# Attention opening: two of the eight projection chunks moved behind the first stacks, and half of the chunks moved to other PSUM banks

**Trace summary.** One profiled execution on the slowest core, in us unless ns is written; L12 is line 12 of the kernel. 1 busy time (PEld: TensorE's weight loads), 2 busy tenths in 40 slices (PEclk: granted clock), 3 DMA queues, 4 the chain that ended last, 5 costly groups with the idle time before them and its releaser, 6 DMA issues. The chain is left out here.

```text
span 2194.2 us, 32403 instructions
## 1 busy us (share of the span) xinstructions
PE 2069.0 (94%) x10968; PEld 1617.7 (74%) x10968; DVE 1680.6 (77%) x2864; ACT 1441.9 (66%) x2823; POOL 1165.0 (53%) x976
## 2 busy tenths in 40 slices
PE   8899896899999999999999999999999999999868
PEld 4566575687778788777887788778777777787655
DVE  4777584878887888788778877886788688868766
ACT  2566524777777777867776778677867776768631
POOL 3554240556556565565565656564656565646531
PEclk9999997999999999999999999999999999999979
DMA  4000011312131212221322122212121221121111
GB/s 163 1 0 0 1 54 40 93 68 87 39 100 58 91 45 91 78 82 38 102 73 73 63 77 73 73 64 80 70 79 56 85 90 62 49 87 58 39 37 39
DMA packets 72194, 140.28 MB, mean 64 GB/s; under 512 B 34449, under 2 KB 35473, under 8 KB 67826
## 3 DMA queue, kind: packets, MB, share of 16 engines
q1 hardware_dynamic: 72050, 138.44, 19.1%
HBM read 134.74 MB, written 3.67 MB: 63 GB/s over the span
## 5 line engine op out<-in xcount | busy, mean ns | idle before, releaser
L92 PE MATMUL p_mix<-x_high,w_x 128*128 128x512 f32 x1024 | 382.3, 435 | 8.9 <-DVE conv L764 7.5
L92 PE MATMUL p_out<-w_out,yT 128*128 128x512 f32 x1536 | 379.7, 396 | 8.0 <-DVE yT L1513 5.8
L1696 POOL TENSOR_TENSOR wq_t<-wq_t,cb 128x1024 f32<-128x1024 f32 x128 | 331.7, 2592 | 79.1 <-DVE cb L1570 73.2
L764 DVE SCALAR_TENSOR_TENSOR conv<-p_mix,unit_small,conv 128x511 f32<-128x511 f32 (+2 forms) x384 | 286.8, 747 | 75.8 <-ACT conv L744 66.8
L92 PEld LDWEIGHTS p_out<-w_out,yT 128*128 128x128 f32 x1536 | 288.7, 190 | 74.3 <-DVE yT L1513 10.1
L92 PE MATMUL p_gate<-w_gate,x_high 128*128 128x512 f32 x1024 | 327.5, 401 | 0.2 <-ACT silu_gate L1406 0.2
L1398 ACT ACTIVATE wq_t<-wq_t,minus_cum 128x128 f32<-128x128 f32 x1024 | 313.9, 389 | 1.4
L92 PEld LDWEIGHTS p_mix<-x_high,w_x 128*128 128x128 f32 x1024 | 194.1, 190 | 71.4 <-issue 22.2
L1335 PEld LDWEIGHTS p_intra<-x_dt,wq_t 128*128 128x128 f32 x2048 | 241.0, 192 | 4.5 <-POOL wq_t L1696 2.2
L1335 PE MATMUL p_intra<-x_dt,wq_t 128*128 128x64 f32 x2048 | 242.8, 272 | 1.0 <-POOL wq_t L1696 1.0
L783 POOL TENSOR_TENSOR w_x<-w_raw_tiles,w_x 128x512 fp32r<-128x512 f32 x64 | 87.5, 1367 | 252.9 <-DVE w_x L772 249.6
(11 more groups left out here) (228 smaller groups left out, 4203.6 us busy)
## 6 DMA issues: line engine op xcount, KB each, us to landing
cum_all<-cum_rows SPq DMA_DIRECT2D x128, 512.0 KB, 3.7
w_staged<-in_w_gate SPq DMA_DIRECT2D x16, 1024.0 KB, 6.0
w_raw_tiles<-in_w_x SPq DMA_DIRECT2D x64, 256.0 KB, 3.0
w_staged<-in_w_out SPq DMA_DIRECT2D x16, 1024.0 KB, 4.9
w_raw_tiles<-in_w_bc SPq DMA_DIRECT2D x16, 256.0 KB, 2.7
x<-in_x SPq DMA_DIRECT2D x1, 2048.0 KB, 17.3
out<-z SPq DMA_DIRECT2D x8, 256.0 KB, 2.0
wqkv<-in_wqkv SPq DMA_DIRECT2D x4, 384.0 KB, 5.5
```

The lines of the kernel that those rows point to most:

```text
L92: last = pe.matmul(dst, left[a](k), right[b](k), start=k == 0 and n_ == 0, stop=stop and k == tiles - 1 and n_ == 2)
L764: m = dve.scalar_tensor_tensor(self.conv[:, par, back:], self.p_mix[:, bank, 0:SEQ - back], w[:, TAPS - 1 - back:TAPS - back], self.conv[: ...
L1696: pool.tensor_tensor(decay[:, k % 2], decay[:, k % 2], cb[:, c].unsqueeze(1).to_broadcast([P, UNIT_HEADS, P]), ALU.mult).then_inc(decay_do ...
```

**Starting point.**

| what | us |
|---|---|
| time, median of 3 runs (lowest, highest) | 2201.43 (2200.91, 2201.49) |
| profiled execution: its own time, its span | 2196.24, 2194.2 |
| share of the span busy: TensorE, VectorE, ScalarE, GpSimd | 94%, 77%, 66%, 53% |
| first and last matmul of the projections | 5.51, about 50.25 |
| VectorE's weight operations, start | 19.27 |
| rotation for iteration 0 on GpSimd | 30.60 to 42.66 |
| low half of w_o on VectorE | 51.64 to 55.14 |
| first transposes of iteration 0 | 65.20 |

**Reference program.**

```python
def _L0_attn_ref(x, w_qkv, w_o):                 # x: 2 x 512 x 512
    qkv = x @ w_qkv                              # 512 -> 16 * (32 + 2 * 8) = 768
    xq, xk, xv = ...                             # 32 heads, 8 heads, 8 heads
    xq, xk = _apply_rope(xq), _apply_rope(xk)
    keys, values = jnp.repeat(xk, 4, axis=1), jnp.repeat(xv, 4, axis=1)
    scores = jnp.einsum('bhsd,bhtd->bhst', xq, keys) * scale
    scores = jnp.where(causal, scores, -jnp.inf)
    out = jnp.einsum('bhst,bhtd->bhsd', jax.nn.softmax(scores), values)
    return out.reshape(bs, seq, 512) @ w_o

def _L0_ffn_ref(x, bases, alphas):               # 4 x 512 x 512 int8, 4 x 512 x 1
    W_q = jnp.sum(alphas * bases.astype(x.dtype), axis=0)
    return jnp.einsum('bsi,oi->bso', x, W_q)

x = _layernorm(x + _L0_attn_ref(...)); x = _layernorm(x + _L0_ffn_ref(...))
x = _layernorm(x + _L1_attn_ref(...)); x = _layernorm(x + _L1_ffn_ref(...))
```

**Patch.** In `attention`, the chunks of the second sequence go to the tile pKO, which is pK and pO made into one tile of four banks. TensorE projects six chunks ahead of the first stacks, chunk 6 behind the stacks, and chunk 7 in two parts, 512 columns behind the fourth unit of maxima and 256 behind the sixth. ScalarE makes the high half of w_o between its evictions of chunks 2 to 5, and evicts chunks 6 and 7 after the keys of iteration 0. GpSimd waits for the whole of the projections at the end of the rotation for iteration 1, not at its start. The second sequence's half of xT is loaded after the quantised weights.

```diff
-        pK = n.ps("pK", [P, 3, 512])
-        pO = n.ps("pO", [P, 512])
+        pKO = n.ps("pKO", [P, 4, 512])
+        pK, pO = pKO[:, 0:3], pKO[:, 3]
...
-                sp.dma_start(xT[:, :, SEQ:], d["xT"].rearrange("(k p) t -> p k t", p=P)[:, :, SEQ:]).then_inc(in_second, 16)
                 sp.dma_start(cos[:], d["cos"]).then_inc(in_tab, 16)
                 sp.dma_start(sin[:], d["sin"]).then_inc(in_tab, 16)
                 sp.dma_start(bases[:], d["bases"].rearrange("(k p) q o -> p k q o", p=P)).then_inc(in_q, 16)
                 sp.dma_start(alphas[:].rearrange("p q o -> p (q o)"),
                              d["alphas"].to_broadcast([P, QUANT * DIM])).then_inc(in_q, 16)
+                sp.dma_start(xT[:, :, SEQ:], d["xT"].rearrange("(k p) t -> p k t", p=P)[:, :, SEQ:]).then_inc(in_second, 16)
...
-                for c in range(CHUNKS):
+                PARTS = ((0, 512), (512, width))
+
+                def project(c, parts):
                     if c == CPS:
                         pe.wait_ge(in_second, 16)
-                    if c >= 2:
+                    if c % CPS >= 2 and parts[0] == PARTS[0]:
                         pe.wait_ge(proj_out, c - 1)
-                    for lo, hi in ((0, 512), (512, width)):
+                    bank_of = pF if c < CPS else pKO
+                    for lo, hi in parts:
                         for k in range(KT):
                             if c == 0 and lo == 0:
                                 pe.wait_ge(in_first[k], 32)
-                            last = pe.matmul(pF[:, 2 * (c % 2) + lo // 512, 0:hi - lo], xT[:, k, c * P:(c + 1) * P],
+                            last = pe.matmul(bank_of[:, 2 * (c % 2) + lo // 512, 0:hi - lo], xT[:, k, c * P:(c + 1) * P],
                                              wqkv[:, k, lo:hi], start=k == 0, stop=k == KT - 1)
-                    last.then_inc(proj_done, 1)
-                pe.wait_ge(proj_out, CHUNKS)
+                    if parts[-1] == PARTS[1]:
+                        last.then_inc(proj_done, 1)
+
+                for c in range(CPS + 2):
+                    project(c, PARTS)
+                pe.wait_ge(proj_out, CPS)
                 pe.wait_ge(consts, CONSTS)
...
                 stacks(-1, 1, claim_first)
+                project(CPS + 2, PARTS)
                 pe.wait_ge(*out_of(-1, ("q", 1)))
                 pe.wait_ge(*out_of(-1, ("k", 0)))
                 for u in range(len(UNITS)):
                     for_maxima(claim_first(("max", u)), 0, u)
+                    if u in (3, 5):
+                        project(CPS + 3, PARTS[u // 2 - 1:u // 2])
+                pe.wait_ge(proj_out, CHUNKS)
...
-                act.wait_ge(in_wo, 16)
-                for k in range(KT):
-                    act.activation(wo_parts[0][:, k], wo[:, k], ACT.Copy).then_inc(wo_high, 1)
+                for c in range(CPS + 2):
+                    empty_projection(c)
+                    if c >= 2:
+                        if c == 2:
+                            act.wait_ge(in_wo, 16)
+                        act.activation(wo_parts[0][:, c - 2], wo[:, c - 2], ACT.Copy).then_inc(wo_high, 1)
...
                 masked_keys(-1, 1)
+                empty_projection(CPS + 2)
+                empty_projection(CPS + 3)
...
-                    if isinstance(it, int) and it < 2:
-
-                        pool.wait_ge(proj_out, CPS if it == 0 else CHUNKS)
+                    if isinstance(it, int) and it == 0:
+
+                        pool.wait_ge(proj_out, CPS)
...
                     pool.tensor_copy(vs[:, par, :, 0:HD], src[:, :, (REP + 1) * HD:]).then_inc(v_done, 1)
+                    if isinstance(it, int) and it == 1:
+                        pool.wait_ge(proj_out, CHUNKS)
```

More of the change, by code:

```diff
@@ L368, in _, with empty_projection @@
             def _(act):
-                for c in range(CHUNKS):
+                def empty_projection(c):
                     act.wait_ge(proj_done, c + 1)
-                    src = pF[:, 2 * (c % 2):2 * (c % 2) + 2].rearrange("p a n -> p (a n)")[:, 0:KV_HEADS * GROUP_COLS]
+                    src = (pF if c < CPS else pKO)[:, 2 * (c % 2):2 * (c % 2) + 2].rearrange("p a n -> p (a n)")
                     act.activation(qkv[:, c // CPS * KV_HEADS:(c // CPS + 1) * KV_HEADS, c % CPS],
-                                   src.rearrange("p (g n) -> p g n", g=KV_HEADS), ACT.Copy).then_inc(proj_out, 1)
-                act.wait_ge(in_wo, 16)
-                for k in range(KT):
-                    act.activation(wo_parts[0][:, k], wo[:, k], ACT.Copy).then_inc(wo_high, 1)
+                                   src[:, 0:KV_HEADS * GROUP_COLS].rearrange("p (g n) -> p g n", g=KV_HEADS),
+                                   ACT.Copy).then_inc(proj_out, 1)
+                for c in range(CPS + 2):
[4 more added lines that the diff above has]
+                        act.activation(wo_parts[0][:, c - 2], wo[:, c - 2], ACT.Copy).then_inc(wo_high, 1)
                 act.wait_ge(consts, CONSTS)
@@ L390, in empty_o @@
                     wait(act, o_flipped, it)
-                    act.activation(oT[:], pO[:], ACT.Copy).then_inc(o_out, 1)
+                    act.activation(oT[:], pO, ACT.Copy).then_inc(o_out, 1)
                 masked_keys(-1, 1)
+                empty_projection(CPS + 2)
+                empty_projection(CPS + 3)
                 def body(it, par):
@@ L467, in normalise @@
                     dve.wait_ge(o_flipped, it + 1)
-                    o = pO[:].rearrange("p (a e) -> p a e", e=VCOLS)
+                    o = pO.rearrange("p (a e) -> p a e", e=VCOLS)
                     dve.reciprocal(inv[:], o[:, :, HD]).then_inc(inv_done, 1)
```

**Forecast.** In attention's opening TensorE was taken to bound the kernel until 50 us, then VectorE to 65 us. Gains of 4.0 and 0.9 us made 4.9 at most, 0.2 allowed for seams: 2196.8 us, range 2194.9 to 2201.0.

**After the run.** Run time stayed within half a per cent, down by 0.25%.

The changed kernel takes 2195.99 us, the median of 16 runs (2190.41 to 2199.85), beside 2201.17 us for the kernel before in its own 16 runs (2193.93 to 2205.61). The ratio is 0.9975, 95% interval 0.9966 to 0.9984: a gain of 5.5 us, between 3.5 and 7.5. Single runs of one kernel differ by 10 us and more, twice the effect, so a single trace says where things stand in the opening and not what the change is worth in all. The profiled execution has a span of 2192.4 us (2194.2 before).

The account below looks back on a forecast made before the run.

Parts of the forecast that it names:

- the first stacks wait for the rotation, 42.66 us: Attention's opening: the first stacks wait for GpSimd's rotation, whose last step ends at 42.66 us, then take 1.5 us.
- chunk 6 follows and ends at 49.4 us, the maxima start 7.0 us earlier: Behind the first stacks: chunk 6 follows at once, ends at 49.4 us; maxima start 7.0 us earlier than at 56.40.
- VectorE runs dry for 1.9 and 1.3 us, so the columns come 4.0 us earlier: Iteration 0's maxima: chunk 7's two parts leave VectorE dry 1.9 and 1.3 us; columns end near 61.2, not 65.20.
- with TensorE fed, the clock is 1.00 in iteration 0, worth 0.9 us: Iteration 0's first transposes: clock at 1.00 in place of 0.50, worth 0.9 us, half of their 1.9 us.
- The way to no gain that was named: Chunk 6: a 2.7 us rotation wait brings half clock, up to 5 us, time near 2202.5 us; no separate chance given.
- everything behind iteration 0 only shifts: Behind iteration 0, to the kernel's end: everything keeps its length and only shifts; no size of its own.

**Why the prediction was right in its sum, and where its steps missed.**

The prediction was 2196.8 us with a range of 2194.9 to 2201.0, and faster by over 0.2% as the likeliest; the measured median is 2195.99 us, at a ratio of 0.9975 (0.9966 to 0.9984).

**The main cause is the move of two projection chunks into time in which TensorE idled.** Before, TensorE projected eight chunks, did the first stacks (the transposes of queries and keys for iteration 0), then waited 3.74 us for VectorE, and was then paced by VectorE through the maxima. With one chunk projected behind the first stacks and one in two parts between the maxima, the maxima start 7.11 us earlier, counted from ScalarE's first copy of a projected chunk (the first eviction), and iteration 0's first transposes lead by 4.44 us (4.87 on the clock of the trace, 60.33 against 65.20). With only the projections moved, and the loads and the split of w_o left as they were, the kernel took 2197.68 us beside 2200.92, ratio 0.9977 (0.9968 to 0.9986), against 0.9975 for the whole change. With only the two orders changed the ratio was 0.9984 (0.9975 to 0.9994), and the maxima started 2.25 us earlier: the orders alone gain too, by a shorter wait for VectorE, but beside the moved projections no further gain of theirs can be told.

**Step "the first stacks wait for the rotation, 42.66 us": right.** They started at 42.56 us, behind 3.08 us of idle that the rotation ended.

**Step "chunk 6 follows and ends at 49.4 us, the maxima start 7.0 us earlier": right.** They started at 48.86 us in an execution whose first eviction came 0.43 us sooner; counted from the eviction the shift is 7.11 us.

**Step "VectorE runs dry for 1.9 and 1.3 us, so the columns come 4.0 us earlier": the mechanism right, the size a little off.** The step's own terms, 7.0 less 1.9 and 1.3, make 3.8 us and columns at 61.4, not the 4.0 us and 61.2 that it states. VectorE idled 1.73 and 0.94 us, and those 2.67 us are what the maxima and columns took longer (11.47 against 8.80), so iteration 0 opened 4.44 us earlier from the eviction. With all of chunk 7 put behind the last maxima, VectorE needed 8.43 us for them.

**Step "with TensorE fed, the clock is 1.00 in iteration 0, worth 0.9 us": wrong.** TensorE idled 2.62 us ahead of the first transposes while VectorE finished the maxima, and the granted clock fell to 0.50 at about 61.3 us. From the first transposes to the values iteration 0 took 10.95 us in place of 11.22, a gain of 0.27. At 1.00, in the kernel with chunk 7 behind the last maxima, it took 9.90, so the term would have been worth 1.3 us if the clock had held. In that kernel the clock fell all the same, only earlier, in chunk 7, which took 7.02 us where the changed kernel's chunk 6 takes 5.33 at 1.00.

**The way to no gain that was named, half clock behind the rotation wait, happens, at less than its price.** The forecast put up to 5 us on it. In the first trace of the changed kernel the clock held through 3.08 us of idle; in the second it fell at 42.7 us, towards the end of 3.05 us of idle, and stacks and chunk 6 took 7.77 us in place of 6.30: 1.5 us, since the clock was back at about 46 us. The Trainium skill, "TensorE: Matmul & The Clock Gate", section "What's actually happening", says that the gate watches a window that runs freely and is not started anew by the kernel. These traces agree in so far as 3.05 to 3.08 us of idle in the same program gave 0.50 once and 1.00 once; the window itself no run here shows. The clock fell as well with only the projections moved (2.75 us of idle, 7.97 us for the same work). With chunk 6 put ahead of the stacks, in that wait, it was 1.00 until 60 us.

**Step "everything behind iteration 0 only shifts": wrong in the traces.** The lead of 5.14 us, at the first product of probabilities and values, was still 5.10 at that product of the last iteration but one (258.10 against 253.00 us) and was 1.64 at the next layer, because the changed kernel's last iteration ran at half clock. The kernel before showed half clock in its last iteration as well, in its second trace, at 269 to 273 us, and with only the projections moved the last iteration ran at 1.00: it is neither new with the change nor certain with the moved projections.

**The sum fits in part by luck.** The forecast added 4.0 and 0.9 us, 4.9 at most, and the lead at the values of iteration 0 was 4.71 us from the first eviction: 0.44 us more than forecast in the start, 0.63 less in the clock. It then took the lead at iteration 0 for the whole gain, and the traces do not keep it. Two traces of the kernel before put the next layer at 274.38 and 275.96 us, two of the changed one at 272.74 and 274.63, 1.5 us apart in the mean, and from there on all four take 1921.4 to 1921.9 us. Those executions do not stand for the medians: the two of the kernel before took 2196.24 and 2197.53 us, under its median of 2201.

The executions whose mean granted clock is on record allow an estimate. Over 26 executions of the changed kernel and 60 of the kernel before, a mean clock higher by 0.001 goes with 1.3 us less. The changed kernel's mean clock was 0.9807 against 0.9789, and at the same clock it was about 2.7 us faster (2.1 to 3.3): at 0.980, for one, 2196.55 us in seven executions against 2200.25 in ten. So by this estimate about half of the gain goes with less half clock, and about half is there without.

What stays open: where in the program the changed kernel meets half clock less often, which was not counted over many traces, and what the other PSUM banks do by themselves, since no kernel changed them alone.

**What to carry to other kernels.**

When one engine stands between two waits, ask what independent work it will do later that could stand there: here the whole change was worth 0.25%, two chunks moved into idle time 0.23% by themselves, and beside that move an earlier finish of VectorE added nothing that could be told. Such work fills the waits of the engine that carries it and opens gaps for the one that it used to feed, so count both, here 7.1 us of start against 2.7 us given back; and price a wait of 1.5 to 4 us of TensorE as a chance of half clock, not as its length alone. With effects of a quarter of a percent and runs that spread over half a percent, read positions in the trace from a common early event and take the worth from many runs.

**What the runs showed of the hardware.**

The granted clock fell behind waits of TensorE of very different length. In the changed kernel 2.62 to 2.64 us of idle ahead of the first transposes of iteration 0 was followed by 0.50 in both traces, and in the kernel before 3.74 us ahead of the maxima in both. With only the two orders changed it fell at 56.9 us, after 1.50 us of idle and 2.5 us of score tiles paced by VectorE; with chunk 6 put ahead of the stacks the same 1.50 us, followed by a part of chunk 7, left it at 1.00. The wait for the rotation was followed by 0.50 in three traces of four (3.05 and 3.08 us, and 2.75 with only the projections moved) and by 1.00 in one (3.08 us). So the length of the wait alone does not tell what the clock does.

GpSimd's rotation of one head takes 12 us or 7 for the same 13 steps. The first, beside VectorE's products and sums of two tensors, runs from 30.16 to 42.41 us; the second starts at 42.55 and ends at 49.31, with VectorE nearly idle (one copy of the queries, 1.28 us). One step of each, in the changed kernel's timeline:

```profile
37.02 1.67 POOL L584 TENSOR_TENSOR q_split<-q_rot,one 128x512 fp32r<-128x512 f32 x1
...
45.99 1.28 POOL L584 TENSOR_TENSOR q_split<-q_rot,one 128x512 fp32r<-128x512 f32 x1
```

The kernel before shows the change within one rotation. VectorE's split of w_o, a subtraction of two tensors, ends there at 55.14 us, and this step takes 0.78 us when it starts ahead of that end and 0.45 behind it:

```profile
54.68 0.78 POOL L554 TENSOR_TENSOR q_rot<-rope_prod 128x128 f32<-128x128 f32 x1
...
55.63 0.45 POOL L554 TENSOR_TENSOR q_rot<-rope_prod 128x128 f32<-128x128 f32 x1
```

Beside VectorE's maxima, whose score tiles lie in PSUM, the 128x512 step takes 1.28 us too (at 63.43 us in the kernel before). So it looks as if the first stacks wait in part for VectorE after all, by way of the engine beside it; how much of the 5 us could be had back by holding VectorE's weights until the rotation is done was not tried.
